# Token rows scattered to per-expert regions during the cross attention, read back by contiguous loads, with W1 streamed per slot

## The edit

- Each token's row is now 264 numbers: the unnormalised x and eight more (two reciprocal deviations, two biases, alpha, the token's number, and the scale of the residual base). The resident x takes this layout too, so that a row is sent as it lies.
- Each expert has a region of 4096 rows in DRAM. In the attention stage the expert and the rank of each token of a group are found by small VectorE operations and five prefix matmuls, with a running count per expert, and four indirect DMAs on GpSimd scatter the group's rows, two groups behind. The affinity is computed from x itself with centred centroids.
- The rows' normalisation and the base leave ScalarE, VectorE and GpSimd in the attention stage. GpSimd does both for each slot instead, just before the slot's transposes.
- There is no slot map and no gather. A slot's rows are 128 neighbouring rows of one region, loaded by SyncE at an address from a small table, after all 32 scatters have landed.
- W1 is no longer kept whole in SBUF. SyncE streams 1 MB per slot into four buffers, the first (expert 0) ahead of the routing, and ScalarE's copy goes. W2 stays resident.
- The matmuls of `keep_clock` between attention and experts go from 10, 26 and 28 to 120 in one piece; the later 4 stay.

```diff
+    XS = D + 8
+    RSTD, NBIAS, ALPHA, TOKEN, BASE_SCALE = D, D + 2, D + 4, D + 5, D + 6
+    CAP = NB * T
+    OUT_OF_BOUNDS = 2 * NB * T
+    rows_dram = nc.dram_tensor("expert_rows", (E * CAP, XS), F32, kind="Internal").ap()
...
-        w1_sb = put("w1_sb", E * KD * F)
         w2_sb = put("w2_sb", E * KF * D)
+        w1_now = [put(f"w1_{k}", KD * F) for k in range(RING)]
...
-            def rows_out(g):
-                sp_.wait_ge(S["b_xhat"], GB * g + GB)
-                sp_.wait_ge(S["b_base"], GB * g + GB)
-                sp_.dma_start(rows_dram.rearrange("(b t) w -> t b w", t=T)[:, bass.ds(g * GB, GB), :],
-                              B["row"].rearrange("p (j w) -> p j w", j=GB)).then_inc(S["b_rows_out"], 16)
+            sp_.wait_ge(S["windows_set"], 1)
+            sp_.dma_start(rows_dram.rearrange("(e r) c -> r e c", e=E)[0:P],
+                          Rm["ge"][:, 0:XS].rearrange("p (o c) -> p o c", o=1).broadcast_to([P, E, XS])) \
+                .then_inc(S["r_windows"], 16)
             next_ct(0)
             sp_.wait_ge(S["a_resid"], 2 * G)
             next_ct(1)
             with sp_.Fori(1, G - 2) as g:
                 next_ct(g + 1)
                 next_c(g)
-                rows_out(g - 1)
                 expert_weights(g)
             next_c(G - 2)
-            rows_out(G - 3)
             expert_weights(G - 2)
-            rows_out(G - 2)
             expert_weights(G - 1)
-            rows_out(G - 1)
-            sp_.wait_ge(S["c_map"], 1)
+            def slot_w1(s, k, e):
+                if not isinstance(s, int) or s >= RING:
+                    sp_.wait_ge(S["d_h_done"], 2 * (s - RING) + 2)
+                sp_.dma_start(split(w1_now[k], KD),
+                              w1_t[bass.ds(e, 1)].rearrange("o (k p) f -> p (o k) f", p=P)).then_inc(w1_in[k], 16)
+            def slot_row(s, k, at):
+                if not isinstance(s, int) or s >= RING:
+                    sp_.wait_ge(S["d_o_ready"], s - RING + 1)
+                sp_.dma_start(slot_rows[:, k, :], rows_dram[bass.ds(at, P), :]).then_inc(row_in[k], 16)
+            slot_w1(0, 0, 0)
+            sp_.wait_ge(S["c_experts"], 1)
+            sp_.wait_ge(S["c_bases"], 1)
+            expert, at = Experts(sp_, 0), Bases(sp_, 0)
+            at(0)
+            sp_.wait_ge(S["r_rows_out"], 16 * TILES)
+            slot_row(0, 0, at(0))
+            slot_w1(1, 1, expert(1))
+            slot_row(1, 1, at(1))
+            slot_w1(2, 2, expert(2))
+            slot_row(2, 2, at(2))
+            slot_row(3, 3, at(3))
             sp_.dma_start(b2_sb, b2.rearrange("(o e) d -> o e d", o=1).broadcast_to([P, E, D])).then_inc(S["ld_b2"], 16)
+            slot_w1(3, 3, expert(3))
+            with sp_.Fori(0, (LOOP - PEEL) // RING) as it:
+                expert, at = Experts(sp_, RING * it + PEEL), Bases(sp_, RING * it + PEEL)
+                for k in range(RING):
+                    slot_w1(RING * it + k + PEEL, k, expert(k))
+                    slot_row(RING * it + k + PEEL, k, at(k))
+            expert, at = Experts(sp_, LOOP), Bases(sp_, LOOP)
+            for s in range(LOOP, SLOTS):
+                slot_w1(s, s % RING, expert(s - LOOP))
+                slot_row(s, s % RING, at(s - LOOP))
...
-            def base_rows(g):
-                if not isinstance(g, int) or g > 0:
-                    pool.wait_ge(S["b_rows_out"], 16 * g)
-                for j in range(GB):
-                    pool.wait_ge(lns[2]["out"], GB * g + j + 1)
-                    pool.nop(nofuse=True)
-                    nc.gpsimd.tensor_tensor(row[:, j, 1, :], x_tile(g, j), xlB[:, j, :], ALU.add) \
-                        .then_inc(S["b_base"], 1)
             def rstd_b(g):
                 pool.wait_ge(lns[1]["out"], GB * g)
                 ln_rstd(pool, 1, g)
+            def rows_out(g):
+                pool.wait_ge(S["r_pos"], g + 1)
+                pool.wait_ge(S["r_row"], g + 1)
+                pool.wait_ge(S["r_alpha"], g + 1)
+                pool.nop(nofuse=True)
+                for j in range(GB):
+                    nc.gpsimd.indirect_dma_start(
+                        out=rows_dram, out_offset=bass.IndirectOffsetOnAxis(ap=pos_i[:, g * GB + j:g * GB + j + 1], axis=0),
+                        in_=x_rows[:, g * GB + j, :], in_offset=None).then_inc(S["r_rows_out"], 16)
+            pool.wait_ge(S["b_csum"], 1)
+            for k in range(KD):
+                nc.gpsimd.tensor_tensor(cent_c[:, k, :], cent_sb[:, k, :], Rm["csum"], ALU.add).then_inc(S["b_centred"], 1)
+            nc.gpsimd.memset(hot[:, GB, :], 0.0).then_inc(S["b_centred"], 1)
             pool.wait_ge(S["ld_wb"], 16 * 4)
+            pool.wait_ge(S["tokens_set"], 2)
+            pool.wait_ge(S["r_windows"], 16)
             add_bv(0)
             rstd_b(2)
-            def step_b(i, has_next, has_stats):
+            def rstd_2(i):
+                if not isinstance(i, int) or i > 0:
+                    pool.wait_ge(S["r_row"], i)
+                ln_rstd(pool, 2, i)
+            def step_b(i, has_next, has_stats, has_rows=True):
                 if has_stats:
                     rstd_b(i + 3)
                 if has_next:
                     add_bv(i + 1)
-                if not isinstance(i, int) or i > 0:
-                    pool.wait_ge(S["b_xhat"], GB * i)
-                ln_rstd(pool, 2, i)
-                base_rows(i)
...
-            def gather(s, k, after=None):
-                if after is not None:
-                    pool.wait_ge(S["d_xT_done"], after + 1)
-                    pool.nop(nofuse=True)
-                nc.gpsimd.tensor_copy(gather_col[k], gather_i[:, bass.ds(s, 1)]).then_inc(S["d_gather_col"], 1)
-                if after is not None:
-                    pool.wait_ge(S["d_o_ready"], after + 1)
-                pool.wait_ge(S["d_gather_col"], s + 1)
+            rows_out(G - 2)
+            rows_out(G - 1)
+            def normal(s, k, turn):
+                pool.wait_ge(row_in[k], 16 * turn + 16)
+                if not isinstance(s, int) or s > 1:
+                    pool.wait_ge(S["d_xT_done"], s - 1)
+                r = slot_rows[:, k, :]
                 pool.nop(nofuse=True)
-                nc.gpsimd.indirect_dma_start(
-                    out=slot_rows[:, k, :], out_offset=None, in_=rows_dram,
-                    in_offset=bass.IndirectOffsetOnAxis(ap=gather_col[k], axis=0)).then_inc(gath[k], 16)
+                nc.gpsimd.tensor_scalar(xhat_d[:, k % 2, :], r[:, 0:D], r[:, RSTD + 1:RSTD + 2], r[:, NBIAS + 1:NBIAS + 2],
+                                        ALU.mult, ALU.add).then_inc(S["d_xhat"], 1)
+                pool.wait_ge(S["d_xhat"], s + 1)
+                pool.nop(nofuse=True)
+                nc.gpsimd.tensor_scalar(r[:, 0:D], r[:, 0:D], r[:, BASE_SCALE:BASE_SCALE + 1], r[:, NBIAS:NBIAS + 1],
+                                        ALU.mult, ALU.add).then_inc(S["d_base"], 1)
             def scatter(s, k):
...
-            def xl_t(n, n_xn):
-                pe.wait_ge(lns[2]["out"], GB * n + GB)
+            def x2_t(n, n_xn):
+                pe.wait_ge(S["b_x2"], GB * n + GB)
                 pe.wait_ge(S["b_xnT_ready"], KD * n_xn)
-                transpose_b(xlB, S["b_xl_transposed"])
+                for k in range(KD):
+                    for j in range(GB):
+                        mm = nc.tensor.transpose(bank[k][:, j * P:(j + 1) * P],
+                                                 x_rows[:, n * GB + j, k * P:(k + 1) * P], ident[:, :])
+                    mm.then_inc(S["b_x2_transposed"], 1)
...
+            def prefix(m):
+                pe.wait_ge(S["r_hot"], m + 1)
+                if not isinstance(m, int) or m > 0:
+                    pe.wait_ge(S["r_ranked"], m)
+                matmul(bank[6][:, 0:(GB + 1) * E], before[:, :], Rm["hot"], start=True, stop=False)
+                for j in range(GB):
+                    later = GB - j
+                    mm = matmul(bank[6][:, (j + 1) * E:(GB + 1) * E], ones[:, :],
+                                Rm["hot"][:, j * E:(j + 1) * E].rearrange("p (o e) -> p o e", o=1).broadcast_to([P, later, E]),
+                                start=False, stop=(j == GB - 1))
+                mm.then_inc(S["r_prefix"], 1)
...
-            keep_clock(10)
-            pe.wait_ge(S["c_step"], 5)
-            matmul(bank[1][:, 0:TILES * E], ones[:, :], Rm["hot"], start=True, stop=True).then_inc(S["c_prefix"], 1)
-            matmul(bank[0][:, 0:TILES * E], before[:, :], Rm["hot"], start=True, stop=True).then_inc(S["c_prefix"], 1)
-            keep_clock(26)
-            for j in range(TILES):
-                pe.wait_ge(S["c_slots"], j // GB + 1)
-                pe.wait_ge(S["c_hi_alpha"], j // GB + 1)
-                mm = matmul(bank[2][:, 0:2 * SP_], split(Cm["lo_hot"], TILES)[:, j, :],
-                            split(Cm["hi_val"], TILES)[:, j, :], start=(j == 0), stop=(j == TILES - 1))
-            mm.then_inc(S["c_prefix"], 1)
...
```

(210 more changed lines are left out.)

305 lines of the change are left out of this document (136 added, 169 removed).

## What the kernel has to compute

```python
x = x + ssm(layernorm(x)) # 4096 tokens x 256
x = x + xattn(layernorm(x), ctx, ctx)
# expert feed-forward, on xl = layernorm(x)
aff    = xl @ centroids.T                    # 4096 x 8
assign = argmax(aff, axis=1)                 # one expert per token
xhat   = (xl - mean(xl)) * rsqrt(var(xl) + 1e-5)
h      = relu((xhat * ln_g[e] + ln_b[e]) @ w1[e].T + b1[e])     # 256 -> 1024
y      = xl + h @ w2[e].T + b2[e]                              # 1024 -> 256
alpha  = sigmoid(aff[e])
x      = x + alpha * y + (1 - alpha) * xl    # e = assign of the token
```

## Baseline

| what | value |
|---|---|
| median of three runs | 666.72 us (663.95 to 666.72) |
| the profiled execution's own time | 663.88 us |
| its span in the profile | 661.8 us |
| TensorE matmul busy | 596.5 us, 90% |
| VectorE busy | 535.3 us, 81% |
| ScalarE busy | 481.9 us, 73% |
| GpSimd busy | 266.4 us, 40% |
| moved by DMA | 52.06 MB |

### One profiled run, no edit

One profiled execution on the slowest core, in us unless ns is written; L12 is line 12 of the kernel. 1 busy time (PEld: TensorE's weight loads), 2 busy tenths in 40 slices (PEclk: granted clock), 3 DMA queues, 4 the chain that ended last, 5 costly groups with the idle time before them and its releaser, 6 DMA issues. The chain is left out here.

```text
span 661.8 us, 13603 instructions
## 1 busy us (share of the span) xinstructions
PE 596.5 (90%) x4050; PEld 532.5 (80%) x4050; DVE 535.3 (81%) x1170; ACT 481.9 (73%) x887; POOL 266.4 (40%) x314
## 2 busy tenths in 40 slices
PE   5878899899999779999959889999999999999991
PEld 4656677677777557889849789999999999999991
DVE  3779999999989585887644939999898989998982
ACT  3788788887886535777722059898989898989880
POOL 3004043142232362676641422445455464463631
PEclk8989999999999789989956999999999999999997
DMA  8500000000000004599977031121211111221200
GB/s 293 152 2 1 0 1 1 0 0 0 1 0 1 1 16 150 171 314 322 307 229 238 16 113 42 55 64 55 59 56 54 61 53 56 60 63 44 69 22 0
DMA packets 34452, 52.06 MB, mean 79 GB/s; under 512 B 2383, under 2 KB 24272, under 8 KB 34292
## 3 DMA queue, kind: packets, MB, share of 16 engines
q1 hardware_dynamic: 29156, 36.19, 17.0%
q0 software_dynamic: 4992, 14.43, 7.3%
q10 hardware_dynamic: 272, 1.05, 0.4%
HBM read 39.07 MB, written 13.50 MB: 79 GB/s over the span
## 5 line engine op out<-in xcount | busy, mean ns | idle before, releaser
L779 PE MATMUL bank<-slot_xT,x_flat 128*128 128x128 f32 x1248 | 145.7, 275 | 1.3 <-DVE slot_xT L1421 1.3
L779 PEld LDWEIGHTS bank<-slot_xT,x_flat 128*128 128x128 f32 x1248 | 142.5, 192 | 1.6 <-issue 1.6
L370 POOL TENSOR_TENSOR yv<-yv,gz 128x512 f32<-128x512 f32 x32 | 53.0, 1665 | 141.6 <-DVE yv L1134 141.6
L1441 DVE TENSOR_TENSOR w_lo<-w_sb,w_hi 128x1024 fp32r<-128x1024 f32 x78 | 95.0, 1219 | 7.2 <-ACT w_hi L1044 7.1
L791 PE MATMUL bank<-w_hi,hT_hi 128*128 128x256 f32 x312 | 91.4, 293 | 2.1 <-DVE slot_o L1448 2.1
L1025 ACT ACTIVATE x_flat<-w_sb 128x2048 f32 x39 | 74.0, 1899 | 22.1 <-DVE idx L1403 22.1
L792 PE MATMUL bank<-w_lo,hT_hi 128*128 128x256 f32 x312 | 88.0, 282 | 0.0
L793 PE MATMUL bank<-w_hi,hT_lo 128*128 128x256 f32 x312 | 87.9, 282 | 0.0
L1044 ACT ACTIVATE w_hi<-w_sb 128x1024 fp32r x78 | 81.2, 1042 | 1.4 <-PE bank L793 1.4
L455 POOL DMA_INDIRECT x_flat<-token_rows,gather_cols x39 | 38.8, 996 | 100.3 <-DVE slot_o L1452 97.0
L1109 DVE SCALAR_TENSOR_TENSOR xc<-bank,lane_sb,xc 128x508 f32<-128x508 f32 (+2 forms) x96 | 64.6, 736 | 10.1 <-ACT xc L840 9.9
(11 more groups left out here) (169 smaller groups left out, 1271.6 us busy)
## 6 DMA issues: line engine op xcount, KB each, us to landing
w_sb<-in_w_t SPq DMA_DIRECT2D x16, 1024.0 KB, 8.2
token_rows<-arena SPq DMA_DIRECT2D x8, 1024.0 KB, 5.4
x_flat<-in_x SPq DMA_DIRECT2D x1, 3072.0 KB, 15.9
arena<-in_ctx_t SPq DMA_DIRECT2D x8, 256.0 KB, 6.9
arena<-in_ctx SPq DMA_DIRECT2D x8, 256.0 KB, 6.4
uu<-in_in_w_t ACTq DMA_DIRECT2D x1, 1024.0 KB, 6.3
x_flat<-in_x SPq DMA_DIRECT2D x2, 512.0 KB, 6.5
x_flat<-in_b SPq DMA_DIRECT2D x1, 1024.0 KB, 5.1
```

Of the source, the lines that this page charges most:

```text
L370: nc.gpsimd.tensor_tensor(yv[:, c, :], yv[:, c, :], gz[par][:, c, :], ALU.mult) \
L779: mm = matmul(bank[2 + 2 * par + half][:, f * P:(f + 1) * P], w1_now[par][:, k * F + at:k * F + at + P], xT_d[:, k, :], start=(k == 0), st ...
L1441: v.tensor_tensor(w2_lo[:, fs, :], split(w2_sb[:, bass.ds(e * (KF * D) + half * 4 * D, 4 * D)], 4), w2_hi[:, fs, :], ALU.subtract).then_in ...
```

## Expected

The prediction took TensorE to bound the slots, a serial chain the stretch before them, and DMA with GpSimd's store waits the attention. It summed 666.7 - 12 (chain) - 4 (attention) = 650 us, range 639 to 662.

## On the chip

The kernel needs nearly the same time, 0.43% less.

The changed kernel takes 663.64 us (median) against 666.06 us for the kernel before in the same rounds, a ratio of 0.9957 with a 95% interval of 0.9939 to 0.9975: 0.4% faster, clear of the noise but well under 2%, where 2.4% was forecast. The profiled execution has a span of 661.1 us, before 661.8 us.

What follows compares the result with a forecast made beforehand.

Steps and rivals of the forecast that it cites:

- The step that failed: Between attention and experts: the 120 keep-clock matmuls take 13.8 us, at 52 in 5.97 us, ending inside the serial chain.
- The chain beside the block: Between attention and experts: ranks, indirect DMAs, landing, slot load and normalisation left at 15 to 17 us; gain about 12 us.
- The attention was said to be paced by its DMA: Attention groups: 97% busy DMA and GpSimd's row-store waits set the period; fewer bytes gain 0.5 us per group, 4 us.
- The slots: Expert slots: TensorE, 208.5 of 220 us busy, stays the limit; VectorE has room and streaming W1 at 158 GB/s fits.
- The feared delay of VectorE's operations by GpSimd's normalisation: Slots: VectorE sets the pace, 0.6 us more each of 39; with no attention gain 678 us; chance of slower 0.07.

## Looking back

### Why 16 us were forecast and 2.4 us came

**The main cause: the matmuls that keep the clock up were lengthened past the work they bridge.** The change replaces three blocks of 10, 26 and 28 calls by one of 120 ahead of the first slot. It runs from 355.2 to 384.4 us on TensorE, while the rows of slot 0 are ready at 367.0 us. With 46 calls in place of 120 and nothing else changed, the first transposes start at 367.7 us and the kernel takes 647.4 us, 0.9712 of the kernel before. So 17 of the roughly 20 us that the change can give were spent on matmuls whose result nobody reads. With no block at all TensorE stood idle and the granted clock fell to 0.50, yet the kernel took 645.6 us in its one run, no longer than with 46 calls.

**The step that failed is a rate read wrongly.** The prediction took a row of 52 matmuls in 5.97 us for 52 calls and came to 13.8 us for 120. But each float32 call leaves two records: the row of 52 was the block of 26 calls, and 120 calls are 240 matmuls. At 5.97 us for 26 calls, or 0.230 us a call, they take 27.6 us; measured were 29.2 us, as the block began at the lower clock (0.50 from 355.2 to 359.2 us). So the block did not end inside the chain beside it, as the prediction had it, but 17 us after it. Counting the calls in the source against the count of the row would have shown it, and with it a gain of about 2 us in this stretch (29.5 less 27.6) and not 12.

The Trainium skill has the same rate from the other side: "FP8 and Floating Point Precision", TensorE Precision Notes, says that true FP32 goes through the array in four passes, and "TensorE: Matmul & The Clock Gate", section "Wait — 56ns, not 53.3ns?", puts a pass of 128 columns at 55.6 ns at the full clock. Worked out from these figures, an estimate: 222 ns a call, 26.7 us for 120. The trace agrees: 32 matmul records of a hidden layer, 16 calls, in 3.57 us are 223 ns a call.

**The chain beside the block was put too long, and its sum does not come out.** It was put at 15 to 17 us for ranks, four scatters, load and normalisation, though the terms given (4, 4 to 6, 2.5, 2.5 and 1) add up to 14 to 16; and 15 to 17 out of 29.9 us leaves a gain of 13 to 15, not of about 12. Measured were 12.5 us, from 355.2 us to the first transposes at 367.7 in the kernel with 46 calls. The ranks, put at 4 us, were ready 1.0 us after the attention (356.2 us). That the one-hots, the map matmuls and the gather give way to something much shorter was right: without the excess of the block the change gives 17 us here (29.5 us from the end of the attention to the first transposes before, 12.5 after).

**The attention was said to be paced by its DMA, and it is paced by TensorE.** The 97% busy DMA engines and GpSimd's waits for the row store were read as the limit; 4 us were expected from taking the bytes away. The one period of 11 us that was read is the shorter of two that take turns, 11.1 and 12.7 us. Yet TensorE's 20.0 busy of 20 us stood in the same line. With the W1 loads taken out of the stage in the kernel before, its full groups still took 11.1 and 12.7 us, so the full DMA was not the limit. With the new prefix matmuls issued twice, the changed kernel became 14.1 us longer, so there TensorE is. For the kernel before, the same is read from its rows and not tested by a run. So the change, which gives TensorE ten more records a group, made a full group slower, from 12.0 us on average (275.5 to 323.5 us) to 13.6 (275.4 to 329.9 us). The ten records take 1.0 us of it. The rest goes with the clock, 0.93 over these groups before and 0.88 after. Before, it falls to 1.2 GHz for some 3 us in every second group, in the changed kernel in every group:

```profile
285.18 1.84 PE L743 MATMUL bank<-small,arena 128*128 128x1 f32 x16
286.88 2.29 PE L749 MATMUL bank<-arena 128*128 128x8 f32 x16
```

```profile
286.90:289.00 2.10, 2.10 (x18) 2.10 (x18) 0.20 (x2) 1.17 (x3) 1.79 (x2) 0.83 0.36 129
289.00:290.00 1.00, 1.00 (x6) 1.00 (x7) 0.72 (x4) 0.00 (x0) 0.69 (x2) 0.50 0.35 127
290.00:291.60 1.60, 1.60 (x9) 1.60 (x9) 0.66 (x5) 0.60 (x1) 1.57 (x2) 0.50 0.26 90
291.60:293.40 1.80, 1.80 (x18) 1.80 (x17) 1.40 (x5) 1.09 (x2) 0.51 (x1) 0.97 0.12 36
```

These are matmuls and then windows of one group of the changed kernel; the fall comes during and after matmuls of 1 and 8 columns, in which TensorE counts as fully busy. Why the clock falls there was not isolated by a run. The Trainium skill, "TensorE: Matmul & The Clock Gate", section "What's actually happening", says that the default state is throttled and activity releases it. The kernel without the block agrees, with clock 0.50 while TensorE stood idle and 0.97 from 370 us on; in the rows above the clock falls though TensorE shows no idle time.

What the full groups lose, the last ones give back: from the seventh of the eight groups on the kernel before needs 32.9 us to the end of the stage (323.5 to 356.4), the changed one 25.3 us (329.9 to 355.2). TensorE stands idle for 8.7 of these microseconds before, at a mean clock of 0.63, and for 1.9 in the changed kernel, at 0.84. Of the 8.7 us, 3.1 are a wait for the normalisation on VectorE, 3.1 for ScalarE's copies and 1.8 for the context's DMA. Both normalisations and the wait for the store are gone from the changed kernel; which of these gives how much was not separated. Net: 1.2 us gained, where 4 were expected.

**The slots were right.** TensorE stays the limit: 6.66 us a slot against 6.65 (start to start of the hidden layers), with W1 streamed at about 160 GB/s and one more operation on VectorE. The feared delay of VectorE's operations by GpSimd's normalisation is small and harmless: VectorE's largest operation takes 1269 ns and took 1219. The last matmuls ran at clock 0.65 in the profiled execution of the changed kernel and at 1.00 in that of the kernel before, 4.6 us against 3.1, which hides another 1.5 us of the gain in the spans.

**The sum.** Between the stages 0.4 us gained (29.5 against 29.2), in the attention 1.2 us, in the slots and the last store 0.9 us lost: 0.7 us between the two spans, where the medians differ by 2.4 us. For the kernel as changed the forecast of 650 us misses by 13.6 us, and 663.6 us lies outside its range. It comes near the kernel with the shorter block, 647.4 us, but by two misses that partly cancel: 17 us between the stages where 12 were forecast, and 1.2 us in the attention where 4 were.

### What to carry to other kernels

Matmuls that only hold the clock are work like any other: whenever the chain that they bridge is shortened, size them again, by the time at which the real operand is ready, and try none at all, which here cost no time that one run could show (645.6 us against 645.2 to 649.1). Before a block is costed from a row of the profile, hold the row's count against the calls in the source. Where an engine shows no idle time in a stage, do not take the waits of the others or a full DMA for the limit: here taking a quarter to a third of the bytes away changed nothing, while 11 us of matmuls added to the busy engine made the kernel 14 us longer.

### What the runs showed of the hardware that was not expected

GpSimd's elementwise operations take about three times as long in slots where VectorE is busy. The operations that normalise the rows of the second slot take 0.56 us each at 370 us, when VectorE is idle; in the steady slots (450 to 550 us of the changed kernel: count, busy us, mean ns) they take 1.5 to 1.7 us, and VectorE's largest operation went only from 1219 ns before to 1269 (the last of these rows):

```profile
L498 POOL TENSOR_SCALAR x_flat<-x_flat 128x256 f32<-128x256 f32 x15 | 25.8, 1721 | 2.6 <-POOL x_flat L494 2.6
L494 POOL TENSOR_SCALAR x_flat<-x_flat 128x256 f32<-128x256 f32 x15 | 22.8, 1517 | 9.3 <-DMA x_flat<-expert_rows 9.3
```

```profile
L1481 DVE TENSOR_TENSOR w_lo<-w_sb,w_hi 128x1024 fp32r<-128x1024 f32 x30 | 38.1, 1269 | 0.9
```

It seems to depend on what VectorE does. In the kernel without the block the same operation of GpSimd takes 0.55 us beside VectorE operations that read PSUM (`bank`), and 0.94 us beside one with two inputs in SBUF:

```profile
374.73 0.55 POOL L498 TENSOR_SCALAR x_flat<-x_flat 128x256 f32<-128x256 f32 x1 [0.17 <-POOL x_flat L494]
374.78 1.12 DVE L1469 TENSOR_SCALAR arena<-bank,lane_sb 128x128 f32<-128x128 f32 x4
...
375.82 0.68 DVE L1475 TENSOR_TENSOR hT_lo<-arena,hT_hi 128x512 fp32r<-128x512 f32 x1
...
375.99 0.94 POOL L498 TENSOR_SCALAR x_flat<-x_flat 128x256 f32<-128x256 f32 x1 [0.17 <-POOL x_flat L494]
```

The Trainium skill, "GPSIMD Engine Reference", section "1. Specifications", has GpSimd's SBUF interfaces shared with VectorE, with contention against VectorE operations that have two SBUF inputs, as L1481 and L1475 have. The rows agree with it, but no run here took one of the two away.
